# Two decoder layers on Trainium2: reciprocals, sum banks and a residual moved in the joints before the layer norms

### Which function is being tuned?

```python
# x: (8, 256, 128), ctx_768: (8, 512, 96); one batch element per core
x = x + _L0_attn_ref(_layernorm(x), ...)                       # a: 16 heads of 64
x = x + _L0_xattn_ref(ctx_768, _layernorm(x), mask, ...)       # b: 2 heads of 64, keys = 512 context + 256 latents
x = x + _L0_ffn_ref(_layernorm(x), ...)                        # c: 8 experts, top 2
x = x + _L1_attn_ref(_layernorm(x), ...)                       # d: one head of 128
x = x + _L1_xattn_ref(_layernorm(x), ctx_768, ...)             # e: 16 heads of 8, then
    #   h = relu(out @ W1 + b1);  return h @ W2 + b2
x = x + _L1_ffn_ref(_layernorm(x), ...)                        # f: 16 experts, top 8, and a shared one
```

### Which lines change?

In layer b one reciprocal over all four denominators replaces two over two, before the first addition; the four units' sums go to banks 6, 6, 0 and 2 rather than two to bank 6 and two to bank 0, and each unit is added as soon as its sum is there. GpSimd waits for the second maximum (`b_max` at 2) before it splits the third weight. In layer d both additions precede both statistics. In layer e TensorE adds the residual with the bias into PSUM, by a product with the identity, ahead of the last output products; statistics and normalisation then read PSUM, and two VectorE copies bring the sums to SBUF later.

```diff
--- before.py
+++ after.py
@@ -272,8 +272,8 @@
                 self.k += 1
                 ins.then_inc(self.s, 1)
 
-            def wait(self):
-                self.eng.wait_ge(self.s, self.k)
+            def wait(self, k=None):
+                self.eng.wait_ge(self.s, self.k if k is None else k)
 
         LAYERS, BIASED, EXPERTS = "abcdef", "bde", "cf"
 
@@ -306,7 +306,7 @@
             return 4 + 2 * (q % 2) if q < last else HIDDEN_BANKS[(last - 1) % len(HIDDEN_BANKS)][q - last]
 
 
-        SUM_BANKS = (6, 0)
+        SUM_BANKS = (6, 6, 0, 2)
         KEY_BANKS = (5, 4, 6, 6)
 
         def maxima_done(k):
@@ -403,6 +403,7 @@
 
             for k, done in enumerate(("b_rrk", "b_rrq")):
                 inverse_roots(RR[:, 8 + 4 * k:12 + 4 * k], SS[:, 8 + 4 * k:12 + 4 * k], S["b_ss"], k + 1, S[done])
+            pool.wait_ge(S["b_max"], 2)
             split(W3H, W3L, W3R, "w3_in", "w3_split", 0, E0 * I0)
             nc.gpsimd.tensor_copy(identr[:, :], ident).then_inc(S["e_constants"], 1)
 
@@ -660,7 +661,7 @@
                 pe.wait_ge(S["b_ptc_dve"], u + 1)
                 pe.wait_ge(S["b_ptc_act"], u + 1)
                 for mt in range(6):
-                    last = mm(pb(SUM_BANKS[u // HX], u % HX * D, (u % HX + 1) * D), PTX[u % 2][:, mt * P:(mt + 1) * P],
+                    last = mm(pb(SUM_BANKS[u], u % HX * D, (u % HX + 1) * D), PTX[u % 2][:, mt * P:(mt + 1) * P],
                               VO[:, (u % 2 * 6 + mt) * D:(u % 2 * 6 + mt + 1) * D], first=mt == 0, last=mt == 5)
                 last.then_inc(S["b_y"], 1)
 
@@ -925,11 +926,14 @@
             pe.wait_ge(S["e_otc"], 1)
             for k in range(2):
                 mm(pb(4 + k, 0, N), col("ew", "w1", k * D, (k + 1) * D), OET[:, :]).then_inc(S["e_h"], 1)
+            pe.wait_ge(S["bias_xb"], nth(BIASED, "e"))
+            for i in range(NT):
+                mm(pb(i, 0, D), ident, XB[:, i * D:(i + 1) * D], last=False)
             pe.wait_ge(S["e_hc"], 2)
             for i in range(NT):
                 for k in range(2):
                     last = mm(pb(i, 0, D), H1E[:, k * N + i * P:k * N + (i + 1) * P],
-                              col("ew", "w2", k * D, (k + 1) * D), first=k == 0, last=k == 1)
+                              col("ew", "w2", k * D, (k + 1) * D), first=False, last=k == 1)
                 last.then_inc(S["e_y"], 1)
 
             pe.wait_ge(S["fg_split"], 2)
@@ -947,7 +951,7 @@
 
                 n, tile = nth(LAYERS, layer), xn[:, D:2 * D]
                 act.wait_ge(S["norm_negmean"], n)
-                A(tile, xt(1), ACT.Identity, bias=negmean[:, 0:1]).then_inc(S["norm_act"], 1)
+                A(tile, pb(1, 0, D) if layer == "f" else xt(1), ACT.Identity, bias=negmean[:, 0:1]).then_inc(S["norm_act"], 1)
                 act.wait_ge(S["norm_rstd"], n)
                 act.wait_ge(S["norm_act"], 2 * n - 1)
                 A(tile, tile, ACT.Copy, scale=rs[:, 1:2]).then_inc(S["norm_act"], 1)
@@ -1201,7 +1205,7 @@
                 return V.tensor_scalar(vs[:, 0:NT], mv3[:, 0:NT, 1], LN_EPS, None, ALU.add)
 
             def statistics(layer, i):
-                o.did(V.bn_stats(st3[:, i, :], xt(i)))
+                o.did(V.bn_stats(st3[:, i, :], pb(i, 0, D) if layer == "f" else xt(i)))
 
             def variance(layer):
                 o.wait()
@@ -1213,9 +1217,14 @@
                 V.tensor_scalar(negmean[:, 0:1], mv3[:, 1, 0:1], -1.0, None, ALU.mult).then_inc(S["norm_negmean"], 1)
 
             def normalise(layer):
+                if layer == "f":
+                    V.tensor_copy(xt(0), pb(0, 0, D))
                 dve.wait_ge(S["norm_rstd"], nth(LAYERS, layer))
-                V.tensor_scalar(xn[:, 0:D], xt(0), mv3[:, 0, 0:1], rs[:, 0:1], ALU.subtract,
+                V.tensor_scalar(xn[:, 0:D], pb(0, 0, D) if layer == "f" else xt(0), mv3[:, 0, 0:1], rs[:, 0:1], ALU.subtract,
                                 ALU.mult).then_inc(S["norm_xn"], 1)
+                if layer == "f":
+                    dve.wait_ge(S["norm_act"], 2 * nth(LAYERS, layer) - 1)
+                    o.did(V.tensor_copy(xt(1), pb(1, 0, D)))
 
             def low_part(dst, src, high, done):
                 V.tensor_tensor(dst, src, high, ALU.subtract).then_inc(done, 1)
@@ -1352,18 +1361,13 @@
                     dve.wait_ge(S["b_y"], u - 1)
                 V.tensor_copy(PTX[u % 2][:, 0:M], pb(4 + u % 2)).then_inc(S["b_ptc_dve"], 1)
 
-            def b_add(i):
-                cs = slice(i * HX, (i + 1) * HX)
-                dve.wait_ge(S["b_y"], (i + 1) * HX)
-                o.did(V.reciprocal(RECB[:, cs], DENB[:, cs]))
-                for hd in range(HX):
-                    u = HX * i + hd
-                    o.wait()
-                    src = xt(i) if hd else XB[:, i * D:(i + 1) * D]
-                    o.did(V.scalar_tensor_tensor(out=xt(i), in0=pb(SUM_BANKS[i], hd * D, (hd + 1) * D),
-                                                 scalar=RECB[:, u:u + 1], in1=src, op0=ALU.mult, op1=ALU.add))
-                o.wait()
-                statistics("c", i)
+            def b_add(u):
+                i, hd = u // HX, u % HX
+                dve.wait_ge(S["b_y"], max(u + 1, HX))
+                o.wait()
+                src = xt(i) if hd else XB[:, i * D:(i + 1) * D]
+                o.did(V.scalar_tensor_tensor(out=xt(i), in0=pb(SUM_BANKS[u], hd * D, (hd + 1) * D),
+                                             scalar=RECB[:, u:u + 1], in1=src, op0=ALU.mult, op1=ALU.add))
 
             b_maximum(0)
             b_maximum(1)
@@ -1375,8 +1379,15 @@
             b_copy(3)
             dve.wait_ge(S["bias_xb"], nth(BIASED, "b"))
             dve.wait_ge(S["b_exp"], UX)
+            o.did(V.reciprocal(RECB[:, :], DENB[:, :]))
             b_add(0)
             b_add(1)
+            o.wait()
+            statistics("c", 0)
+            b_add(2)
+            b_add(3)
+            o.wait()
+            statistics("c", 1)
 
 
             def e_whole_keys(g):
@@ -1549,12 +1560,15 @@
             dve.wait_ge(S["d_exp"], NT)
             o.did(V.reciprocal(RECD[:, :], DEND[:, :]))
             dve.wait_ge(S["bias_xb"], nth(BIASED, "d"))
+            o.wait()
+            summed = []
             for i in range(NT):
                 dve.wait_ge(S["d_y"], i + 1)
-                o.wait()
                 o.did(V.scalar_tensor_tensor(out=xt(i), in0=pb((4, 2)[i], 0, D), scalar=RECD[:, i:i + 1],
                                              in1=XB[:, i * D:(i + 1) * D], op0=ALU.mult, op1=ALU.add))
-                o.wait()
+                summed.append(o.k)
+            for i in range(NT):
+                o.wait(summed[i])
                 statistics("e", i)
 
 
@@ -1620,11 +1634,8 @@
             V.tensor_copy(US[GY % 2][:, :], pb(6, 0, N)).then_inc(S["e_uc"], 1)
             e_over_sums(2)
             e_over_sums(GY - 1)
-            dve.wait_ge(S["bias_xb"], nth(BIASED, "e"))
             for i in range(NT):
                 dve.wait_ge(S["e_y"], i + 1)
-                o.did(V.tensor_tensor(xt(i), pb(i, 0, D), XB[:, i * D:(i + 1) * D], ALU.add))
-                o.wait()
                 statistics("f", i)
 
             experts("f", F_INNER, router1, weigh1,
```

### Where does the old version spend its time?

The page is one execution under the profiler, slowest core; times in us unless marked ns, Lnnn a source line. Parts: engine busy times, 40 slices in busy tenths (PEclk is TensorE's granted clock), DMA queues, the critical chain, the costliest instruction groups (busy, mean ns, idle before and its releaser), DMA issues.

```text
span 187.2 us, 3360 instructions; the slowest of 8 cores (185.6 to 187.2 us)
## 1 busy us (share of the span) xinstructions
PE 170.9 (91%) x1201; PEld 122.0 (65%) x1207; DVE 108.4 (58%) x303; ACT 103.4 (55%) x247; POOL 77.2 (41%) x145
## 2 busy tenths in 40 slices
PE   7689999999997979998999878899999998899992
PEld 2356676767663547958999555546565545599992
DVE  0627576666514466467965735499887111466665
ACT  2347577777932453555975554746675863373340
POOL 2303576666833499514920302299930000133340
PEclk9999999999999999999999999999999999999999
DMA  5999998200000000000000060000000000000000
GB/s 105 199 417 326 331 344 273 94 31 0 0 4 0 0 0 0 4 0 0 4 0 2 7 232 4 0 0 0 4 0 0 4 0 0 0 4 0 2 4 28
DMA packets 2564, 11.32 MB, mean 60 GB/s; under 512 B 274, under 2 KB 787, under 8 KB 1780
## 3 DMA queue, kind: packets, MB, share of 16 engines
q1 hardware_dynamic: 2548, 11.11, 18.6%
HBM read 10.98 MB, written 0.13 MB: 59 GB/s over the span
## 4 chain that ended last, share of the span: by engine, by line
PE 65%; DVE 13%; ACT 8%; POOL 5%; DMA 5%; issue 3%; SPq 1%; DVEq 0%
PE PP L235 60%; DMA pack_xw<-in_xw 5%; DVE e_max L1575 3%; POOL a_probs L391 3%; PE PP L509 2%; DVE a_negmax L1252 2%; ACT a_probs L970 2%; PE PP L656 2%; ACT e_probsT L1175 1%; POOL rstd L354 1%; PE PP L458 1%; DVE pack_start L1405 1%; DVE bn_parts L1204 1%; DVE x_normed L1217 1%; DVE a_probsT L1259 1%
## 5 line engine op out<-in xcount | busy, mean ns | idle before, releaser
L354 POOL TENSOR_TENSOR rstd<-var_eps,minus_half 128x2 f32<-128x2 f32 (+1 forms) x7 | 5.3, 752 | 57.2 <-DVE var_eps L1201 51.6
L235 PE MATMUL PP<-ones_for_clock 128*128 128x512 bf16 x89 | 23.7, 402 | 1.8 <-POOL ones_for_clock L376 1.3
L1175 ACT ACTIVATE e_probsT<-PP 128x512 f32<-128x512 f32 x32 | 17.8, 601 | 7.7 <-PE PP L235 7.4
L391 POOL TENSOR_SCALAR a_probs<-a_probs,a_recip 128x256 f32<-128x256 f32 x32 | 14.9, 483 | 13.1 <-DVE a_recip L1264 13.0
L1575 DVE TENSOR_REDUCE e_max<-PP 128x2 f32<-128x1024 f32 x16 | 19.0, 1219 | 1.8 <-PE PP L235 1.7
L970 ACT ACTIVATE a_probs<-PP,a_negmax 128x256 f32<-128x256 f32 x32 | 14.8, 473 | 7.4 <-DVE a_negmax L1252 7.4
L235 PEld LDWEIGHTS PP<-ones_for_clock 128*128 128x128 bf16 x95 | 9.1, 102 | 12.9 <-issue 5.1
L1405 DVE SCALAR_TENSOR_TENSOR pack_start<-PP,router,pack_start 128x128 f32<-128x128 f32 x50 | 14.3, 344 | 5.1 <-PE PP L235 5.0
L235 PEld LDWEIGHTS PP<-e_q_with_max,e_k_stacked 128*128 128x128 f32 x64 | 9.2, 188 | 6.6 <-issue 3.7
L235 PE MATMUL PP<-e_q_with_max,e_k_stacked 128*128 128x256 f32 x64 | 13.0, 309 | 0.2 <-ACT e_probsT L1175 0.2
L443 POOL TENSOR_TENSOR hidden<-silu,up 128x256 f32<-128x256 f32 x9 | 6.7, 741 | 14.3 <-ACT silu L1092 14.3
(11 more groups left out here) (252 smaller groups left out, 435.3 us busy)
## 6 DMA issues: line engine op xcount, KB each, us to landing
c_w<-in_w SPq DMA_DIRECT2D x2, 1024.0 KB, 14.3
pack_fw<-in_fw SPq DMA_DIRECT2D x1, 1104.0 KB, 30.2
f_gate<-in_fg SPq DMA_DIRECT2D x1, 1088.0 KB, 21.4
f_up<-in_fu SPq DMA_DIRECT2D x1, 1088.0 KB, 6.3
pack_cw<-in_cw SPq DMA_DIRECT2D x1, 1028.0 KB, 19.2
pack_ew<-in_ew SPq DMA_DIRECT2D x1, 838.0 KB, 20.5
a_wqk<-in_wqk SPq DMA_DIRECT2D x1, 768.0 KB, 10.7
pack_aw<-in_aw SPq DMA_DIRECT2D x1, 768.0 KB, 12.2
```

Source lines behind the costliest of these rows:

```text
L235: return mm_(o, l, r, start=first, stop=last)
L391: last = nc.gpsimd.tensor_scalar(PA[h % 4][:, cs], PA[h % 4][:, cs], RECA[:, 2 * h + i:2 * h + i + 1], 1.0, ALU.mult, ALU.mult)
L1175: A(PTE[k][:, 2 * j * N:(2 * j + 2) * N], pb(turned_bank(u)), ACT.Exp, scale=1.0 / math.sqrt(EY)).then_inc(S["e_exp"], 1)
```

### What were the times without the change?

| | before |
|---|---|
| measured times, us | 188.97, 191.73, 205.12 (median 191.73) |
| the profiled execution's own time | 189.09 us |
| span of its slowest core | 187.2 us (185.6 to 187.2) |
| PE busy | 170.9 us (91%) |
| DVE busy | 108.4 us (58%) |
| ACT busy | 103.4 us (55%) |
| POOL busy | 77.2 us (41%) |
| granted TensorE clock | 1.000 (0.999 on one core) |
| chain that ended last | PE 65%, DVE 13%, ACT 8%, POOL 5%, DMA 5% |

### What happened to the run time?

New time over old: 0.9899, so faster.

The kernel after took 188.23 us (median of 20 executions, 187.79 to 191.27), the kernel before, run beside it, 191.04 us (188.97 to 205.12). The ratio is 0.9899 with a 95% interval of 0.9869 to 0.9929: 1.9 us faster (1.4 to 2.5), within 2%. Every ratio leaves out executions in which a whole die ran at a mean granted clock of 0.81 to 0.86, and those over 1.5% longer than the fastest of the same kernel, here one of the kernel after and several of before; two experiments kept one execution each and have no ratio. The medians, over all twenty, are 2.8 us apart, the fastest executions (188.97 and 187.79 us) 1.2 us.

What follows compares the result with a forecast made beforehand. After the change TensorE was to pace the span across three joints between layers. The gains 0.5 + 0.15 + 0.15 + 0.05, about 0.85 us of 187.2, went with a forecast of 188.6 us, between 187.4 and 190.8.

Steps and rivals of the forecast that it cites:

- The held bias: Cross attention, start: the first b_bias falls from 0.65 to some 0.15 us; 0.5 us gained, all of it kept.
- The end of cross attention: A reciprocal and an addition, about 0.6 us, leave the chain; behind TensorE's products only 0.15 us comes through.
- Self attention: Additions and statistics back to back save the waits between them, about 0.15 us, and nothing of TensorE hides it.
- Last joint: Second cross attention: 0.3 us of addition leaves the chain to the norm; 0 to 0.1 us comes through.
- The way to slower: GpSimd's later split ends after the variance, inverse root a microsecond or more late, identity products delay output products: 190.4 us.

### Why was the prediction right, and what it missed?

**The outcome and its main cause.** The change gave 1.9 us (1.4 to 2.5) of 191, within 2% as forecast, and 188.23 us lies in the range of 187.4 to 190.8. The main cause is shorter chains in the joints between layers: from the norm after the first attention to that of the last experts the kernel takes 101.38 us instead of 102.65, 1.27 us less on all eight cores. Each part put in alone gives its own share of that: GpSimd's later start 0.50 us, the additions of the first cross attention 0.32, the order in self attention 0.33, the residual on TensorE 0.13, together 1.28, where the prediction had put them at 0.85. The rest, some 0.6 us, is for the most part a clock effect that the prediction did not have. That the time forecast, 188.6 us, lies so near the measured one is partly luck: it stands 0.5 us below the profiled execution of the kernel before (189.09 us), one of its fastest, but 2.4 us below its median, and the clock effect had been put at nothing.

**The held bias: right, and the size too.** The prediction said that a one-element bias of VectorE, 0.65 us long, was held by the GpSimd subtraction beside it, that holding GpSimd back would give 0.5 us, and that TensorE behind it would keep all of it. With GpSimd's wait alone the bias took 0.16 us and the stretch fell by 0.50 us; without the wait both came back, and two biases ended within 0.02 us of the subtraction beside each. The Trainium skill, in "SBUF — State Buffer", section "SBUF: two separate sides", says that a VectorE operation with two SBUF inputs and a GpSimd operation that reads SBUF exclude each other for the whole instruction; the trace agrees, 0.65 us against 0.16.

**The end of cross attention: right mechanism, mis-sized.** A reciprocal and an addition, about 0.6 us, left the chain behind the last sums, and the prediction let only 0.15 us through, as key products and clock products of TensorE stand in program order ahead of the transposes. With the additions alone it was 0.32 us. The bound was read off the start of a weight load at 82.72 us, which had itself waited 0.96 us for the variance. But TensorE had lost more than those 0.15 us there: its six key products took 3.14 us before and 2.74 us with the additions alone, 0.40 us less. Of these 0.40 us ScalarE kept a part: it copies the second keys (0.60 us) before its half of the norm, and the second transpose waited 0.20 us for that half.

**Self attention: mis-sized.** The term was 0.15 us and measured 0.33. The gaps between the operations in the trace of before come to 0.17 us, and only these were counted. The operations also overlap once nothing is waited for between them: the statistics start 0.09 us before the second addition ends, and two of them take 0.48 us where one takes 0.29. The stretch from first addition to aggregation fell from 1.49 to 1.12 us. More is hardly to be had there while the clock products stand: the eight of them end at 116.71 us, as the transposes begin.

**Last joint: nearly right.** 0 to 0.1 us was expected behind twelve clock products; the residual alone gave 0.13. The variance, counted from the start of the output products, came 0.47 us earlier (1.81 us behind it, before 2.28), and all but 0.13 of it was lost: the clock products end only 3.75 us behind that start in both kernels. That the identity products, 0.61 us, would fit into TensorE's wait for the Relu was right.

**What was missed: the clock.** The prediction took the spread of the executions for noise. Part of it was a loss that the change removes. Before, TensorE waits 0.85 us for the first probabilities of cross attention; on one core the granted clock was seen to fall from full to half speed (2.4 to 1.2 GHz) some 2.6 us behind that wait, and to stay there for about 7 us, which cost 3.1 us (27.78 for 24.67). Cores with the mean clock that this leaves, 0.982, were 20 of 184 in the kernel before, and 13 of 23 executions had at least one; since the slowest of eight cores is timed, one is often enough. With the wait shortened to 0.36 us by the change they were 1 of 160. With the wait filled by three more clock products in the old kernel, and no chain changed, they were 0 of 96 and the time was 0.65 us less (ratio 0.9966, 0.9929 to 1.0004), or 1.35 us by the medians of all executions; with GpSimd's wait taken out of the new one they were 11 of 96 and the ratio to before was only 0.996. The page "TensorE: Matmul & The Clock Gate" of the Trainium skill, section "Part 1: The HAM clock gate", says that the activity of TensorE decides between these two clocks; the counts agree. The size of this part, 1.9 less 1.27, is a difference of a ratio and a trace and no better than its interval, 0.1 to 1.2 us. It is rather too low, as the ratio does not count the longest executions: the medians of the two kernels are 2.8 us apart, which would leave 1.5, while their fastest executions are 1.2 apart, about what the shorter chains give.

**The way to slower** did not happen: GpSimd's split began 2.96 us later, as estimated, and ended with 1.06 us to spare ahead of the inverse root; the identity products ended 0.11 us before they would have delayed anything.

### What carries over to other kernels?

A few operations taken out of a joint count up to the next engine that works in program order: read what TensorE and ScalarE have queued ahead of the step that is waited for, and take the end of their work, not the start of a weight load that itself waited. A tiny VectorE operation that takes several times its usual duration and ends with a GpSimd one is held by it, and moving the GpSimd work costs nothing while that engine has slack. In a program on eight cores, count the cores with a slightly lower mean granted clock over many executions before calling the spread noise: one wait of TensorE under a microsecond was worth some half of what all the shortened chains gave by the ratio, and as much as they gave by the medians.

### What did the runs show of the hardware that was not expected?

- With a wait of TensorE of 0.84 to 0.87 us, and clock products of 2.12 us before it, about one core in ten (42 of 432) had a mean clock near 0.982; with waits of 0.19 to 0.38 us in the same place almost none had (1 of 288). The place of the fall was seen in one trace; for the other cores only the mean clock is known.
- On that core the fall came not in the wait but some 2.6 us later, with TensorE busy, and about 7 us at half clock cost 3.1 us. On another core of the same execution the clock stood at half from about 13 to 16 us, behind a wait of 1.81 us for the first weights.
- Two statistics of 0.29 us without a wait between them took 0.48 us, two additions of 0.35 us took 0.70: one pair overlaps and the other does not.
